# Folding Wq and Wk into one matrix, with split operands for values and queries, in a four-layer graph kernel

## The edit

Before layer 1, TensorE turns Wq and Wk (8 transposes) and multiplies Wq'Wk, scaled on its way out of PSUM, with a few columns for the biases. The rows of x, split into a high and a low part, then serve as keys; the product with Wk is gone. Values are made from split operands (six fp32r products for four fp32 instructions), with two more columns that carry bk. Queries are made from split operands too, for two tiles at a time in two halves (`o` = 0, 1). Queries of the first two tiles are made together at the end of layer 1. The low part of the transposed rows is now VectorE's, between the two halves of the incidences, and TensorE's values wait for it; GpSimd copies both parts to the keys. bv is added by GpSimd when it keeps the rows.

The diff, cut to its core:

```diff
@@ gpsimd
-                nc.gpsimd.tensor_copy((X2 if L is L1 else X)[:, t, :], xn[:, s, :]).then_inc(L["rows"], 1)
+                    nc.gpsimd.tensor_tensor(X2[:, t, :], xn[:, s, :], bv_sb[:, :], ALU.add).then_inc(L["rows"], 1)
...
+                    w = t - 1
+                    pool.wait_ge(L1["xT_hi"], w + 1)
+                    nc.gpsimd.tensor_copy(keyT_hi[:, :, tile_cols(w)], xT_hi[:, 1 - s, :, :]).then_inc(L1["keys"], 1)
+                    pool.wait_ge(L1["xT_lo"], w + 1)
+                    nc.gpsimd.tensor_copy(keyT_lo[:, :, tile_cols(w)], xT_lo[:, 1 - s, :, :]).then_inc(L1["keys"], 1)
@@ scalar
+                nc.scalar.activation(q_hi[:, o, :], q_ps, ACT.Identity, bias=q_bias[:, o:o + 1])\
+                    .then_inc(L2["q_hi"], 1)
@@ vector
+            def queries_lo(t, o, q_ps):
+                dve.wait_ge(L2["q_hi"], t + o + 1)
+                nc.vector.scalar_tensor_tensor(q_lo[:, o, :], q_ps, q_bias[:, o:o + 1], f32(q_hi[:, o, :]),
+                                               ALU.add, ALU.subtract).then_inc(L2["q_lo"], 1)
+            def fold_lo():
...
+                if isinstance(t, int) and t == 1:
+                    fold_lo()
...
                     if q == 1 and isinstance(t, int) and t == TILES + 1:
-                        queries_lo(0)
+                        dve.wait_ge(L2["q_hi"], DC)
+                        for o in range(DC):
+                            queries_lo(0, o, q_first[o])
                         full_edges()
...
                     if q == 2 and active(t, 3):
                         w = t - 3
-                        nc.vector.tensor_tensor(vf[:, :], value_out, bv_sb[:, :], ALU.add).then_inc(L1["value"], 1)
-                        for c in range(DC):
-                            nc.vector.scalar_tensor_tensor(keyT_lo[:, c, tile_cols(w)], key_out[:, c, :], ...
+                        dve.wait_ge(L1["xT_hi"], w + 1)
+                        nc.vector.tensor_tensor(xT_lo[:, 1 - s, :, :], xT_out1, f32(xT_hi[:, 1 - s, :, :]),
+                                                ALU.subtract).then_inc(L1["xT_lo"], 1)
+                if active(t, 3):
...
+                    nc.vector.tensor_tensor(opA_lo[:, w, :], value_out[:, 0:D], f32(opA_hi[:, w, :]), ALU.subtract)\
+                        .then_inc(L1["value_lo"], 1)
@@ tensor
+            def fold_rows():
+                for rows_out, wT in ((wq_rows_out, wqT_sb), (wk_rows_out, wkT_sb)):
+                    for k in range(DC):
+                        for c in range(DC):
+                            last = nc.tensor.transpose(rows_out[:, k, c * P:(c + 1) * P], wT[:, c, k * P:(k + 1) * P],
+                                                       ident[:, :])
+            def fold_products():
+                for c in range(DC):
+                    cols = slice(c * P, (c + 1) * P)
+                    for k in range(DC):
+                        nc.tensor.matmul(m_out[:, c, :], wq_rows[:, k, cols], wk_rows[:, k, :],
+                                         start=k == 0, stop=k == DC - 1)
...
+                if isinstance(t, int) and t == HELD:
+                    fold_rows()
                 if isinstance(t, int) and t == HELD + 1:
+                    fold_products()
...
+            def queries(t, o, q_ps):
+                wait(pe, L2["q_lo"], t + o)
+                cols, pair = slice(o * P, (o + 1) * P), bass.ds(t * P, 2 * P)
+                for c in range(DC):
+                    nc.tensor.matmul(q_ps, m_hi[:, c, cols], keyT_hi[:, c, pair], start=c == 0, stop=False)
+                    nc.tensor.matmul(q_ps, m_hi[:, c, cols], keyT_lo[:, c, pair], start=False, stop=False)
+                    last = nc.tensor.matmul(q_ps, m_lo[:, c, cols], keyT_hi[:, c, pair],
+                                            start=False, stop=c == DC - 1)
...
                     if q == 2 and active(t, 2):
                         v = t - 2
-                        for o in range(DC):
-                            for c in range(DC):
-                                last = nc.tensor.matmul(key_out[:, o, :], wkT_sb[:, c, o * P:(o + 1) * P],
-                                                        xT_tile[:, s, c, :], start=c == 0, stop=c == DC - 1)
+                        pe.wait_ge(L1["xT_lo"], v + 1)
+                        wait(pe, L1["value_lo"], v)
                         for c in range(DC):
-                            last = nc.tensor.matmul(value_out, xT_tile[:, s, c, :], wvT_sb[:, c, :],
-                                                    start=c == 0, stop=c == DC - 1)
+                            nc.tensor.matmul(value_out, xT_hi[:, s, c, :], wv_hi[:, c, :], start=c == 0, stop=False)
+                            nc.tensor.matmul(value_out, xT_hi[:, s, c, :], wv_lo[:, c, :], start=False, stop=False)
+                            last = nc.tensor.matmul(value_out, xT_lo[:, s, c, :], wv_hi[:, c, :],
+                                                    start=False, stop=c == DC - 1)
...
-                if active(t, 0) and not (isinstance(t, int) and t < 2):
-                    queries(t)
+                pair = s == 0 and active(t, 0) and not (isinstance(t, int) and t < 2)
+                if pair:
+                    queries(t, 0, q_out)
...
                     attend(1)
+                    if pair:
+                        queries(t, 1, q_out)
                     transpose_weights(3)
```

More of the change, by code:

```diff
@@ L110, in build @@
         X = sb("X", [P, TILES, D])
+        with nc.sbuf_tensor("XT_low", [P, N], F32) as heads, \
+                nc.sbuf_tensor("wv_hi", [P, DC, D + 2], F32R) as wv_hi, \
+                nc.sbuf_tensor("wv_lo", [P, DC, D + 2], F32R) as wv_lo:
+            pass
         XT = sb("XT", [P, DC, N])
@@ L140, in build @@
         deg, count = deg_count[:, 0, :], deg_count[:, 1, :]
-        sign_out = sb("sign_out", [P, N], mybir.dt.bfloat16)
+        with nc.sbuf_tensor("sign_out", [P, N], mybir.dt.bfloat16) as sign_out:
+            pass
+        q_hi = sb("q_hi", [P, DC, 2 * P], F32R)
+        q_lo = sb("q_lo", [P, DC, 2 * P], F32R)
+        q_bias = sb("q_bias", [P, DC])
+        row_bias = sb("row_bias", [P, 1])
+        row_part = sb("row_part", [P, TILES])
         signs = sb("signs", [P, TILES])
@@ L209, in build @@
         xT_out1 = bank[0][:, 0:D].rearrange("p (c q) -> p c q", c=DC)
-        key_out = bank[1][:, 0:D].rearrange("p (c q) -> p c q", c=DC)
-        value_out = bank[2][:, 0:D]
-        q_out = bank[3][:, 0:D].rearrange("p (c q) -> p c q", c=DC)
+        value_out = bank[2][:, 0:D + 2]
+        wq_rows_out, wk_rows_out = (bank[k][:, :].rearrange("p (k d) -> p k d", k=DC) for k in (0, 2))
+        m_out = bank[1][:, :].rearrange("p (c d) -> p c d", c=DC)
+        fold_columns = bank[3][:, 0:8]
+        q_first = [bank[3][:, o * D:(o + 1) * D] for o in range(DC)]
+        q_out = bank[3][:, 0:D]
         xT_out2 = bank[3][:, D:2 * D].rearrange("p (c q) -> p c q", c=DC)
@@ L239, in build @@
         L0 = named("l0", "in0 in1 hi lo chunk_used acc branch y stats mv veps rstd xn")
+        F = named("fold", "rows_ps wq_rows wk_rows m_ps hi lo columns")
         L1 = named("l1", "in0 in1 rc_diag rc_ps heads inc acc y stats mv veps rstd xn rows "
-                         "signs xT_ps xT xT_all key_ps key_hi key_lo value_ps value value_hi value_lo")
-        L2 = named("l2", "in0 in1 q_ps qf q_hi q_lo scores masked mx nmax exp tr_ps w_hi w_lo attended "
+                         "signs xT_ps xT_hi xT_lo keys value_ps row_part value_hi value_lo")
+        L2 = named("l2", "in0 in1 q_ps q_hi q_lo scores masked mx nmax exp tr_ps w_hi w_lo attended "
                          "rsum y stats mv veps rstd xn rows xT_ps xT xT_all mixed "
@@ L565, in step1 @@
                         wait(act, L1["value_ps"], w - 1)
-                        wait(act, L1["xT_all"], w - 1)
-                        nc.scalar.activation(xT_tile[:, 1 - s, :, :], xT_out1, ACT.Copy).then_inc(L1["xT"], 1)
+                        wait(act, L1["keys"], (w - 1) * 2)
+                        nc.scalar.activation(xT_hi[:, 1 - s, :, :], xT_out1, ACT.Copy).then_inc(L1["xT_hi"], 1)
                     if q == 1 and active(t, 0):
@@ L749, in step0 @@
                     split_lo(L0, *chunk)
+                if isinstance(t, int) and t == HELD + 1:
+                    dve.wait_ge(F["rows_ps"], 2)
+                    nc.vector.tensor_copy(wk_rows, wk_rows_out).then_inc(F["wk_rows"], 1)
                 if isinstance(t, int) and t == TILES:
@@ L789, in mask_scores @@
                                                accum_out=mx[:, q:q + 1]).then_inc(L2["masked"], 1)
[L791 to L794, removed]
-                for c in range(DC):
[L796 to L802, removed]
+            def queries_lo(t, o, q_ps):
[3 more added lines that the diff above has]
+            def fold_lo():
+                dve.wait_ge(F["hi"], 3)
+                dve.wait_ge(F["columns"], 2)
```

(114 more changed lines are left out.)

85 lines of the change are left out of this document (45 added, 40 removed).

## What the kernel has to compute

```python
def _L2_gnn_ref(x, spatial_encoding, edge_encoding, Wq, bq, Wk, bk, Wv, bv):   # N = 2048 rows, D = 256
    q = x @ Wq.T + bq
    k = x @ Wk.T + bk
    v = x @ Wv.T + bv
    scale = 1.0 / jnp.sqrt(jnp.asarray(q.shape[-1], q.dtype))
    a = q @ k.T * scale + spatial_encoding + edge_encoding
    attn = jax.nn.softmax(a, axis=-1)
    return attn @ v
...
x = _layernorm(x + _L0_gnn_ref(x, adj, L0_gnn_weight), axis=-1)    # relu(normalized adj @ x @ weight)
x = _layernorm(x + _L1_gnn_ref(x, adj), axis=-1)                   # (adj + head) @ x, divided by its row sum
x = _layernorm(x + _L2_gnn_ref(x, adj, adj, ...), axis=-1)
x = _layernorm(x + _L3_gnn_ref(x, adj, ...), axis=-1)
```

## Baseline

| what | before |
|---|---|
| time, median of 3 runs | 562.65 us (562.33 to 563.56) |
| the profiled execution's own time | 562.75 us |
| its span in the profile | 560.8 us |
| PE (TensorE matmul) busy | 526.7 us, 94% |
| DVE (VectorE) busy | 382.4 us, 68% |
| ACT (ScalarE) busy | 210.9 us, 38% |
| POOL (GpSimd) busy | 102.7 us, 18% |
| the chain that ended last | PE 86%, DVE 7%, issue 2% |

### Profiler output for the unedited kernel

The page is one execution under the profiler, slowest core; times in us unless marked ns, Lnnn a source line. Parts: engine busy times, 40 slices in busy tenths (PEclk is TensorE's granted clock), DMA queues, the critical chain, the costliest instruction groups (busy, mean ns, idle before and its releaser), DMA issues.

```text
span 560.8 us, 10184 instructions
## 1 busy us (share of the span) xinstructions
PE 526.7 (94%) x3346; PEld 470.5 (84%) x3346; DVE 382.4 (68%) x802; ACT 210.9 (38%) x345; POOL 102.7 (18%) x234
## 2 busy tenths in 40 slices
PE   1989999999999999999998999999999999999982
PEld 0569998999888888888886898988888898988881
DVE  3889868777888787888865555666665555566542
ACT  3478543444335434444322333333222233333220
POOL 0332433122111211111120001111111111111112
PEclk9999999999999999999999999999999999999996
DMA  8969865454342424232320222111222222211200
GB/s 349 413 242 393 346 231 216 150 192 181 130 171 76 150 75 150 81 144 93 132 76 0 77 77 84 58 46 75 84 84 84 84 75 84 84 50 49 81 9 22
DMA packets 13271, 72.86 MB, mean 130 GB/s; under 512 B 1856, under 2 KB 4160, under 8 KB 5184
## 3 DMA queue, kind: packets, MB, share of 16 engines
q1 hardware_dynamic: 12240, 68.04, 33.2%
q10 hardware_dynamic: 1008, 4.52, 2.0%
HBM read 70.46 MB, written 2.10 MB: 129 GB/s over the span
## 4 chain that ended last, share of the span: by engine, by line
PE 86%; DVE 7%; issue 2%; ACT 1%; POOL 1%; DMA 1%; ACTq 0%; DVEq 0%; POOLq 0%
PE psum L1107 19%; PE psum L1244 6%; PE psum L1146 5%; PE psum L1148 5%; PE psum L1147 5%; PE psum L1245 5%; PE psum L1246 5%; PE psum L1229 4%; PE psum L1089 3%; PE psum L1091 3%; PE psum L1090 3%; PE psum L1270 3%; PE psum L1193 2%; PE psum L1197 2%; PE psum L1138 2%; PE psum L1044 2%
## 5 line engine op out<-in xcount | busy, mean ns | idle before, releaser
L1107 PE MATMUL psum<-X,incidences 128*128 128x256 f32 x512 | 117.9, 379 | 1.2 <-DVE incidences L724 1.2
L1107 PEld LDWEIGHTS psum<-X,incidences 128*128 128x128 f32 x512 | 95.0, 190 | 13.4 <-issue 1.7
L593 ACT ACTIVATE part_hi<-psum 128x512 fp32r<-128x512 f32 x64 | 36.5, 596 | 160.7 <-PE psum L1229 160.7
L1244 PE MATMUL psum<-opA_hi,part_hi 128*128 128x256 f32 x256 | 77.9, 304 | 3.7 <-DVE part_lo L860 2.6
L1246 PE MATMUL psum<-opA_hi,part_lo 128*128 128x256 f32 x256 | 72.3, 282 | 0.0
L1245 PE MATMUL psum<-opA_lo,part_hi 128*128 128x256 f32 x256 | 72.3, 282 | 0.0
L860 DVE TENSOR_TENSOR part_lo<-psum,part_hi 128x512 fp32r<-128x512 f32 x64 | 42.7, 688 | 28.8 <-ACT part_hi L593 28.8
L1244 PEld LDWEIGHTS psum<-opA_hi,part_hi 128*128 128x128 f32 x256 | 48.7, 190 | 9.4 <-issue 5.9
L1089 PE MATMUL psum<-opA_hi,part_hi 128*128 128x256 f32 x192 | 54.5, 284 | 1.9 <-DVE part_lo L693 1.9
L1146 PE MATMUL psum<-keyT_hi,q_hi 128*128 128x512 f32 x128 | 53.4, 417 | 2.5 <-DVE q_lo L801 1.4
L1090 PE MATMUL psum<-opA_lo,part_hi 128*128 128x256 f32 x192 | 54.3, 283 | 0.0
(11 more groups left out here) (148 smaller groups left out, 1005.8 us busy)
## 6 DMA issues: line engine op xcount, KB each, us to landing
raw<-adjT_dram SPq DMA_DIRECT2D x30, 1024.0 KB, 4.8
raw<-adj_dram SPq DMA_DIRECT2D x22, 1024.0 KB, 4.8
X<-adj_dram SPq DMA_DIRECT2D x6, 1024.0 KB, 5.8
X<-adjT_dram SPq DMA_DIRECT2D x2, 1024.0 KB, 15.9
XT<-xT_dram ACTq DMA_DIRECT2D x1, 2048.0 KB, 19.5
X<-x_dram SPq DMA_DIRECT2D x2, 1024.0 KB, 6.4
out_dram<-out_tile SPq DMA_DIRECT2D x16, 128.0 KB, 1.7
stage<-hwvT_dram ACTq DMA_DIRECT2D x1, 512.0 KB, 6.6
```

The costliest lines, as they stand in the source:

```text
L1107: last = nc.tensor.matmul(acc_weighted[s], inc[s][:, j * P:(j + 1) * P], X[:, j, :], start=j == 0, stop=j == TILES - 1)
L1244: nc.tensor.matmul(attended, hi, opA_hi[:, j, :], start=j == 0, stop=False)
```

## Expected

The prediction took TensorE to bound both changed stages. Its terms, -9 (layer 1), -3 (queries), +5 (fold), +1.5 (low parts of folded weights) and +1 (end of layer 1), gave -4.5 us: 558 us, range 551 to 566.

## Timing with the edit

The kernel now needs 1.6% more time.

| what | after |
|---|---|
| time, median of 4 runs | 572.28 us (568.13 to 574.11) |
| before, beside it, 4 runs | 562.74 us (562.33 to 563.56) |
| ratio | 1.0157, 95% interval 1.0096 to 1.0218 |
| the profiled execution's own time, and its span | 568.13 us, 566.3 us |

The profiled execution is the shortest of the four, so its trace shows less than the median's loss. These are lines of the page of the kernel after: the span, busy time by engine, the granted clock of TensorE (PE) in 40 slices, and the chain that ended last.

What follows compares the result with a forecast made beforehand.

Steps and rivals of the forecast that it cites:

- layer 1, with the low parts of the folded weights: Layer 1's loop over VectorE at 8.4 us a tile: -9 us over fourteen tiles, +1.5 us for VectorE's low parts.
- the fold of Wq and Wk, before layer 1: Before layer 1: 36 added TensorE instructions at up to 0.14 us, at most 5 us, all on TensorE's line.
- 0.45 us on seven pairs, 3 us: Layer 2: queries at 2.18 us a pair become twelve products, 1.44, plus perhaps 0.3 for a second wait; 3 us saved.
- TensorE bounds both stages that change: Layers 1 and 2: TensorE, 94% busy, sets the time; keys, values and queries have no idle time before them.
- The boundary: End of layer 1: tile 14's values wait behind VectorE's work, about 2 us, partly given back by shorter queries: +1 us.
- The strongest way to slower: Layer 1: VectorE's loop swallows all 9 us while fold and boundary costs stay, about 567 us; slower overall had 0.16.

## Review

### Why the prediction was wrong

It forecast 558 us, faster, and the kernel took 572.28 us, against 562.74 before. The main cause is in layer 2. The forecast took TensorE to bound that layer, and so credited its shorter queries with 3 us; but the queries that went had stood in a time in which TensorE has to wait for VectorE anyhow. Its wait there rose from 2.6 to 12.8 us, and the stretch became 4.6 us longer in the first trace, that of an execution of 568.13 us. The terms of the sum beside that trace:

| term | forecast, us | first trace, us |
|---|---|---|
| layer 1, with the low parts of the folded weights | -7.5 | -7.8 |
| the fold of Wq and Wk, before layer 1 | +5 | +5.2 |
| queries, layer 2 | -3 | +4.6 |
| end of layer 1 | +1 | +3.5 |
| all | -4.5 | +5.5 |

The median lies 4 us above the time of that execution. A second trace of the same kernel shows where such time can come from: TensorE's clock fell at the fold, and layer 1 started 3.4 us later. With VectorE's order at the end of layer 1 mended the time fell from 570.15 to 564.00 us; with that order, and the fold's products moved or scattered so that the clock stayed up, it came to 560.93 and 560.75 us.

**Layer 1 was right.** The loop over VectorE (residual sum, normalisation, first half of the incidences, low part of the rows, values, last quarter of the sums) was put at 8.4 us a tile where TensorE's own work would have been 8.2. The trace has 8.35 us between two tiles' values. The sum had -9 and +1.5 for this stage, and it is 7.8 us shorter.

**The fold was right in its work and wrong in its cost.** It was put at 5 us, and layer 1 starts 5.2 us later in the first trace. But in a second execution it started 8.6 us later: after a wait of 1.4 us, among a bunch of products with one or two columns, the granted clock fell, and it stood near 0.5, which is 1.2 GHz, for ten microseconds. With VectorE's order at the end of layer 1 mended, and the products moved one tile on or the narrow ones scattered among the sums, the traces show 1.00 there, and about 3 us came back (ratio to before 0.9973 and 0.9966, against 1.0026 with that order and the fold in its place). The sum had no term for the clock at all. In the kernel before it stood at 1.00 until about the last 10 us, where it fell behind a wait of 3.05 us. That trace could have warned that a new wait of such length may cost more than itself; that a shorter one can, with nearly empty products behind it, stood in no trace then.

**The step that failed: "0.45 us on seven pairs, 3 us" for the queries, and with it the premise that TensorE bounds both stages that change.** The 1.09 us a tile had been read from start to start, and that was right. What was not asked is whether the instruction behind them could start earlier. It could not: the weighted sum needs the low part of the softmax weights, which VectorE makes after the last masking and the maximum. The first weighted sum starts 2.35 us after the first transposes with 0.7 us of queries in between, with none, and with six idle products added; before the change it was 2.18 us, with 1.09 us of queries and no wait. Adding 5.0 us of products into the steps without queries left the time at 570.24 us, against 570.15, and the wait fell by 5.0 us. So the queries of before were nearly free, and the first half of the new ones is free as well. What was added is paid for: two tiles took 426.49 - 395.24 = 31.25 us before and 429.99 - 397.74 = 32.25 us after, by the trace 0.7 us for the second half of the queries, which stands in another place, and twice 0.17 us for VectorE's longer work on the maximum; no run takes these two apart. Taking two groups of weight transposes ahead of the last scores got 4.3 us back; the rest of the wait then stood behind the exponential.

**The boundary was mis-sized.** "About 2 us, partly given back, 1 us" was 3.5 us net in the first trace: waits of 3.42 and 1.28 us, and about 2.4 us for the half clock behind the first of them (scores' products at 1.2 GHz until 297 us), less the 1.3 us of waits that the kernel before had there and what the shorter products gave. The row order that causes it was seen, but the chain was not added up: from the last first-query product at 287.52 to the values at 291.22 stand, in VectorE's line, the normalisation, the first queries' low part, six small operations and the low part of the rows. With the two low parts of rows earlier in VectorE's line this stretch takes 10.8 us, against 17.0 with the change as it was and 13.5 before it, so the shorter products do pay here once these waits are gone.

**The strongest way to slower was a wrong one.** It was VectorE's loop swallowing the gain of layer 1, at 567 us. That gain arrived in full, and the kernel was slower all the same.

What stays open: why the clock falls at the fold in one execution and not in the next, and how much of the unchanged kernel's scatter of 568 to 574 us is due to it. One execution of the changed kernel, at 574.11 us, had a mean clock of 0.932; no trace shows where its clock was low.

### What to carry to other kernels

Before crediting a shorter product, ask what the instruction behind it waits for: work on the busiest engine that covers another engine's chain can be free, and taking it away then only turns it into a wait. When a value gets a new maker, add up everything that stands ahead of it in that engine's line at the stage's ends, where the steady order does not hold. And on TensorE a wait costs more than itself if the clock falls behind it, so put small preparatory products where they need not wait, or among wide ones; here either was enough.

### What the hardware showed that was not expected

The granted clock stood at one of two levels, 1.00 (2.4 GHz) and 0.50 (1.2 GHz); stretches between them hold a change. It fell after 3.42 us of idling at the end of layer 1, and it also fell with TensorE 100% busy by the profile (10.00 of 10.00 us, clock 0.53), after 1.36 us of idling and some six instructions with one or two columns. At the low level split products of 256 columns start 0.21 us apart, at the high one 0.12. The Trainium skill, in "TensorE: Matmul & The Clock Gate", Part 1 (The HAM clock gate), says that the clock has these two levels, that idling lowers it, and that the moment at which it rises differs between runs of one kernel; the traces agree with all three (behind the same wait of 3.42 us the clock came back 5.7 us after TensorE went on in one execution, and 3.5 us after in another). What these runs show beside that is the fall in a stretch that the profile calls busy: the narrow products count as busy time there, and the clock fell among or behind them in four of five traces.
